# One perceiver layer: first weight in halves with later loads held back, score hand-over by query tile, output stage joined to the value stage

**Profiler page.** One profiled execution on the slowest core, in us unless ns is written; L12 is line 12 of the kernel. 1 busy time (PEld: TensorE's weight loads), 2 busy tenths in 40 slices (PEclk: granted clock), 3 DMA queues, 4 the chain that ended last, 5 costly groups with the idle time before them and its releaser, 6 DMA issues.

```text
span 490.5 us, 5782 instructions
## 1 busy us (share of the span) xinstructions
PE 425.5 (87%) x2278; PEld 333.1 (68%) x2278; DVE 341.7 (70%) x471; ACT 218.9 (45%) x332; POOL 84.1 (17%) x57
## 2 busy tenths in 40 slices
PE   5599999959999999959999673999985967889786
PEld 4488988838888888748888562887762733546573
DVE  4224466958987699695799278023898689999962
ACT  1433465464765334466663701133554234356152
POOL 2720000000000000000001736000000015944800
PEclk8699999998999999979999795999995879999979
DMA  8914055554944466654444202000000000000001
GB/s 317 420 77 152 21 171 192 210 198 173 319 195 171 172 257 257 258 193 151 171 172 171 86 1 86 0 1 0 2 2 0 1 0 0 1 2 23 21 3 43
DMA packets 9099, 57.52 MB, mean 117 GB/s; under 512 B 1008, under 2 KB 1264, under 8 KB 2416
## 3 DMA queue, kind: packets, MB, share of 16 engines
q1 hardware_dynamic: 7200, 43.52, 24.1%
q10 hardware_dynamic: 1872, 13.63, 7.4%
HBM read 56.10 MB, written 1.05 MB: 117 GB/s over the span
## 4 chain that ended last, share of the span: by engine, by line
PE 63%; DVE 22%; ACT 6%; issue 4%; POOL 3%; DMA 2%; SPq 0%; ACTq 0%; DVEq 0%
PE ps L484 19%; PE ps L295 17%; PE ps L507 15%; DVE wst L393 3%; POOL arena L442 3%; DVE wst L1153 2%; DVE wst L392 2%; PE ps L679 2%; DVE wt L1060 2%; DMA wst<-in_xattn_wq 2%; PE ps L494 2%; PE ps L660 2%; PE ps L639 2%; DVE arena L1005 1%; DVE pT L1028 1%
## 5 line engine op out<-in xcount | busy, mean ns | idle before, releaser
L507 PE MATMUL ps<-arena,pT 128*128 128x512 f32 x408 | 100.3, 403 | 5.3 <-DVE pT L1028 5.3
L748 ACT CAST arena<-stage 128x1024 fp32r<-128x1024 f32 x64 | 64.0, 1048 | 82.0 <-PE ps L484 43.1
L484 PE MATMUL ps<-arena 128*128 128x512 f32 (+1 forms) x432 | 93.4, 378 | 0.0
L295 PE MATMUL ps<-arena 128*128 128x512 f32 x336 | 82.8, 409 | 11.2 <-DVE arena L320 5.9
L507 PEld LDWEIGHTS ps<-arena,pT 128*128 128x128 f32 x408 | 77.6, 194 | 21.8 <-DVE pT L1028 6.0
L484 PEld LDWEIGHTS ps<-arena 128*128 128x128 f32 x432 | 77.8, 188 | 14.9
L295 PEld LDWEIGHTS ps<-arena 128*128 128x128 f32 x336 | 66.7, 200 | 26.6 <-issue 6.6
L442 POOL TENSOR_TENSOR arena<-wst,arena 128x2048 fp32r<-128x2048 f32 x7 | 33.5, 4796 | 243.3 <-ACT arena L726 243.3
L320 DVE TENSOR_TENSOR arena<-ps,arena 128x512 fp32r<-128x512 f32 x32 | 21.3, 688 | 65.5 <-ACT arena L314 65.5
L1005 DVE TENSOR_TENSOR arena<-stage,arena 128x1024 fp32r<-128x1024 f32 x32 | 37.7, 1220 | 12.8 <-ACT arena L748 12.8
L314 ACT CAST arena<-ps 128x512 fp32r<-128x512 f32 x32 | 17.9, 591 | 64.1 <-PE ps L295 41.2
(11 more groups left out here) (109 smaller groups left out, 532.1 us busy)
## 6 DMA issues: line engine op xcount, KB each, us to landing
stage<-in_ctxT SPq DMA_DIRECT2D x16, 1024.0 KB, 4.8
stage<-in_ctx SPq DMA_DIRECT2D x16, 1024.0 KB, 4.8
wst<-in_ffn_gate SPq DMA_DIRECT2D x4, 1024.0 KB, 8.7
wst<-in_ffn_up ACTq DMA_DIRECT2D x4, 1024.0 KB, 4.9
wst<-in_ffn_down ACTq DMA_DIRECT2D x4, 1024.0 KB, 5.5
x_sb<-in_x SPq DMA_DIRECT2D x4, 256.0 KB, 3.2
wst<-in_xattn_wq SPq DMA_DIRECT2D x1, 1024.0 KB, 8.3
wst<-in_xattn_wk SPq DMA_DIRECT2D x1, 1024.0 KB, 10.3
```

The source lines that it names most:

```text
L295: last = nc.tensor.matmul(HALF[n][:, m, :], a[u][:, c, m * P:(m + 1) * P], b[v][:, c, :], start=(c == 0 and j == 0), stop=(c == DC - 1 and ...
L484: last = nc.tensor.matmul(S[s % 2][:, q, 0:n], qT[u][:, c, b * L + q * P:b * L + (q + 1) * P], keys[v][:, c, :], start=(c == 0 and j == 0) ...
L507: last = nc.tensor.matmul(PV[:, q, :], pT[u % 2][m][:, t, q * P:(q + 1) * P], vals, start=(u == 0 and t == 0 and j == 0), stop=(u == CPB a ...
L748: nc.scalar.copy(kv[i % 2][0][:, 2 * s:2 * s + 2, :], KSRC[i % 2][:, 2 * s:2 * s + 2, :]).then_inc(kv_hi, 1)
```

**Timings so far.**

| | before |
|---|---|
| median of 3 runs (lowest to highest) | 490.13 us (489.46 to 490.95) |
| profiled execution | 492.32 us |
| its span | 490.5 us |
| mean granted TensorE clock | 0.927 |
| PE busy | 425.5 us (87%) |
| VectorE (DVE) busy | 341.7 us (70%) |
| ScalarE (ACT) busy | 218.9 us (45%) |
| GpSimd (POOL) busy | 84.1 us (17%) |
| chain that ended last | PE 63%, DVE 22%, ACT 6%, issue 4%, POOL 3%, DMA 2% |

**Reference program.**

```python
x = x + xattn(layernorm(x), ctx)       # keys and values: ctx itself, and the layer's own k_new, v_new
x = x + linear_attn(layernorm(x))      # 16 heads of 32, feature maps on q and k, causal, RMS norm
x = x + ffn(layernorm(x))              # ternary weights, 8-bit activations, Hadamard before w_down

def xattn(h, ctx):
    q, k_new, v_new = h @ wq.T, h @ wk.T, h @ wv.T
    k = concatenate([ctx, k_new], axis=1)
    v = concatenate([ctx, v_new], axis=1)
    attn = softmax(q @ k.T / sqrt(512))
    return (attn @ v) @ wo.T
...
def linear_attn(h):
    q, k, v = h @ wq.T, h @ wk.T, h @ wv.T
    ...
    return o @ wo.T
```

**Change tried.** Three groups of edits.

At the head, wq is loaded and rounded in two halves; VectorE subtracts the first half and GpSimd the second in two chunks; wk's load waits for the last tile of x and wv's for wq; five more small matmuls run on PE between the transposes and the first projection.

At the turn from scores to values, the maximum, the exponent, the transposes, the split and the first value product are done for one query tile at a time.

At the output, the weights wo, wq, wk, wv of the two projections go to places of their own and are loaded from SyncE's queue during batch 1's value stage; batch 0's result is transposed and split inside batch 1's value stage; the product with wo, the layer norm, and its transposes are interleaved by tile. GpSimd subtracts in chunks of 512 columns, VectorE takes wv. The steps of the FFN's weight quantisation move one block earlier.

```diff
-            for n, w in enumerate((xwq, xwk, xwv)):
-                sp.dma_start(wst[:, n, :], w).then_inc(w_loaded[n], 16)
+            for n in range(2):
+                cols = slice(n * 2 * D, (n + 1) * 2 * D)
+                sp.dma_start(wst[:, 0, cols], xwq[:, cols]).then_inc(wq_loaded[n], 16)
+            sp.wait_ge(x_loaded[T4 - 1], 16)
+            sp.dma_start(wst[:, 1, :], xwk).then_inc(w_loaded[1], 16)
+            sp.wait_ge(wq_loaded[1], 16)
+            sp.dma_start(wst[:, 2, :], xwv).then_inc(w_loaded[2], 16)
...
             for i in range(2, 32):
                 load_item(i)
+                if i == 26:
+                    sp.wait_ge(scores, 2 * (2 + B * CPB))
+                    sp.dma_start(wo_raw.rearrange("p c e -> p (c e)"), xwo).then_inc(wo_loaded, 16)
+                if i == 29:
+                    sp.wait_ge(pT_full, parts(1, 3))
+                    sp.dma_start(awk_raw.rearrange("p c e -> p (c e)"), awk).then_inc(awk_loaded, 16)
+            sp.wait_ge(val_lo, 2 * (2 * CPB - 1))
+            sp.dma_start(stage[:, 0, :, :].rearrange("p r d -> p (r d)"), awq).then_inc(awq_loaded, 16)
+            sp.wait_ge(val_lo, 2 * 2 * CPB)
+            sp.dma_start(stage[:, 1, :, :].rearrange("p r d -> p (r d)"), awv).then_inc(awv_loaded, 16)
...
-            weight_low(0, 0, w0)
...
+            pool.wait_ge(wq_hi, 2)
+            for c in (2, 3):
+                nc.gpsimd.tensor_tensor(w0[1][:, c, :], XSRC[0][:, c, :], raw(w0[0][:, c, :]), ALU.subtract)\
+                    .then_inc(wq_lo_pool, 1)
...
             transpose_round(pe, 0, h_ready, 0)
+            stay_warm(5, 7)
+            round_banks(pe, 1, range(4), fresh=0)
             pe.wait_ge(w_lo, 1)
-            round_banks(pe, 1, range(4), fresh=0)
...
-                transpose_probs(b, 0)
-                for u in range(PU):
+                transpose_probs(b, 0, (0,))
+                transpose_probs(b, 0, (1,))
+                weigh(b, 0, (0,))
+                transpose_probs(b, 1)
+                weigh(b, 0, (1,))
+                for u in range(1, PU):
                     if u + 1 < PU:
                         transpose_probs(b, u + 1)
                     weigh(b, u)
...
+                    if b and u == 5:
+                        acc_transposes(0)
+
+            pe.wait_ge(wo_lo, DC)
+            wo_product(0)
+            acc_transposes(1)
+            wo_product(1)
+            wo_product(2)
+            h_transposes(0)
+            wo_product(3)
+            pe.wait_ge(awv_lo, 1)
+            pe.wait_ge(ht_lo, 1)
+            round_banks(pe, N1, (0,))
+            h_transposes(1)
+            round_banks(pe, N1, (1,))
+            pe.wait_ge(ht_lo, 2)
+            round_banks(pe, N1, (2, 3))
+            pe.wait_ge(awq_lo, DC)
+            round_banks(pe, N1 + 1, range(4))
+            pe.wait_ge(awk_lo, DC)
...
-                exponent(b, 0)
+                exponent(b, 0, (0,))
+                probs_high(b, 0, (0,))
+                exponent(b, 0, (1,))
+                probs_high(b, 0, (1,))
                 exponent(b, 1)
-                values_high(b, 1)
-                probs_high(b, 0)
+                values_high(b, 1, (0,))
...
-                maxima(b)
-                values_low(b, 0)
-                weights_step(16 * b + CPB - 1)
-                probs_low(b, 0)
-                values_low(b, 1)
+                last = 1 + CPB * (b + 1)
+                raw_scores(last, (0,))
+                maximum(b, 0)
+                values_low(b, 0, (0,))
+                raw_scores(last, (1,))
+                maximum(b, 1)
+                probs_low(b, 0, (0,))
+                values_low(b, 0, (1,))
+                probs_low(b, 0, (1,))
+                values_low(b, 1, (0,))
```

More of the change, by code:

```diff
@@ L30 @@
 PU = CPB + 1
+PN = PU + 1
 def perceiver_layer(nc, x, ctx, ctxT, consts, small, xwq, xwk, xwv, xwo, awq, awk, awv, awo,
@@ L76, in perceiver_layer @@
         w1 = slot(W1_SLOT)
-        kT = slot(HT_SLOT)
+        wo = slot(Q_SLOT)
+        kT = [[vn[v][:, 2 * b:2 * b + 2, :].rearrange("p a (h n) -> p (a h) n", n=L) for v in range(2)] for b in range(B)]
         kv = [w1, w0]
@@ L147, in perceiver_layer @@
         out_stored = sem("out_stored")
+        wo_loaded = sem("wo_loaded")
+        awq_loaded = sem("awq_loaded")
+        awv_loaded = sem("awv_loaded")
+        awk_loaded = sem("awk_loaded")
+        wo_hi = sem("wo_hi")
+        wo_lo = sem("wo_lo")
+        awq_hi = sem("awq_hi")
+        awq_lo = sem("awq_lo")
+        awv_hi = sem("awv_hi")
+        awv_lo = sem("awv_lo")
+        awk_hi = sem("awk_hi")
+        awk_lo = sem("awk_lo")
+        acc_full = sem("acc_full")
+        kt_hi = sem("kt_hi")
+        kt_lo = sem("kt_lo")
+        o_full = sem("o_full")
+        ht_full = sem("ht_full")
+        ht_hi = sem("ht_hi")
+        ht_lo = sem("ht_lo")
         pool_init = sem("pool_init")
@@ L157, in perceiver_layer @@
         lo_done = sem("lo_done")
+        wq_loaded = [sem(f"wq_loaded{n}") for n in range(2)]
+        wq_hi = sem("wq_hi")
+        wq_lo_dve = sem("wq_lo_dve")
+        wq_lo_pool = sem("wq_lo_pool")
         w_hi = sem("w_hi")
@@ L250, in perceiver_layer @@
                   (PX, None, w0, None)]
-        HALF = [half[n] for n in (0, 1, 0, 1, 1, 0, 1, 0, 1, 0, 0)]
-        N1, N2 = 4, 10
+        HALF = [half[n] for n in (0, 1, 0, 1, 0, 1, 0, 0)]
+        N1, N2 = 4, 7
         Q1T, K1T = w0, w1
@@ L264, in splits_before @@
             return sum(4 for r in ROUNDS[:n] if r[0] not in (PX, PR))
-        def xupds_before(n):
-            return sum(4 for r in ROUNDS[:n] if r[0] == PX)
         def banks_free(pe, n, m):
[L270 to L282, removed]
+            if n in (2, 3):
+                pe.wait_ge(lo_done, splits_before(n - 2) + m + 1)
+            elif n == N2 - 1:
+                pe.wait_ge(v1_done, m + 1)
         def split(pe, n):
@@ L331, in tile_stats @@
             else:
[L332 to L333 removed]
+                if which == 1:
+                    dve.wait_ge(o_full, t + 1)
+                else:
+                    dve.wait_ge(full, fulls_before(n) + t + 1)
+                bank = OUTB[t] if which == 1 else t
+                nc.vector.tensor_tensor(x_sb[:, t, :], x_sb[:, t, :], ps[:, bank, :], ALU.add).then_inc(x_upd, 1)
                 dve.wait_ge(x_upd, T4 * (which - 1) + t + 1)
@@ L487, in score, with transpose_probs, weigh @@
                     last.then_inc(scores, 1)
-            def transpose_probs(b, u):
-                pe.wait_ge(probs_ready, PU * b + u + 1)
+            def transpose_probs(b, u, tiles=range(QT)):
+                pe.wait_ge(probs_ready, parts(b, u, tiles[-1]))
                 for t in range(KT if u < CPB else 2):
-                    for q in range(QT):
+                    for q in tiles:
                         block_of = sraw[:, u, q, t * P:(t + 1) * P] if u < CPB else oraw[:, b, q, t * P:(t + 1) * P]
-                        last = nc.tensor.transpose(TPb[u % 2][:, t, q * P:(q + 1) * P], block_of, ident)
+                        last = nc.tensor.transpose(tp_of(u, q)[:, t, :], block_of, ident)
                 last.then_inc(pT_full, 1)
-            def weigh(b, u):
-                pe.wait_ge(pT_lo, PU * b + u + 1)
-                if u == 0 and b:
+            def weigh(b, u, tiles=range(QT)):
+                pe.wait_ge(pT_lo, parts(b, u, tiles[-1]))
+                if u == 0 and b and tiles[0] == 0:
                     pe.wait_ge(a_norm, QT)
@@ L514, in totals, with acc_transposes, wo_product, h_transposes @@
                 nc.tensor.matmul(TOT, ones[:, :], asum[:, :], start=True, stop=True).then_inc(ffn_tot, 1)
+            def acc_transposes(b):
+                pe.wait_ge(a_norm, QT * (b + 1))
+                pe.wait_ge(ffn_sum, 3)
+                for t in range(QT):
+                    for c in range(DC):
+                        last = nc.tensor.transpose(ACCT[b][:, c, t * P:(t + 1) * P], acc[:, QT * b + t, c * P:(c + 1) * P], ident)
+                last.then_inc(acc_full, 1)
+            def wo_product(m):
+                b, q0 = m // QT, m % QT * P
+                pe.wait_ge(kt_lo, b + 1)
+                for c in range(DC):
+                    for j, (u, v) in enumerate(PASS):
+                        last = nc.tensor.matmul(ps[:, OUTB[m], :], kT[b][u][:, c, q0:q0 + P], wo[v][:, c, :],
+                                                start=(c == 0 and j == 0), stop=(c == DC - 1 and j == 2))
+                last.then_inc(o_full, 1)
+            def h_transposes(b):
+                for t in range(QT):
+                    pe.wait_ge(h_ready, T4 + QT * b + t + 1)
+                    for c in range(DC):
+                        last = nc.tensor.transpose(HTT[b][:, c, t * P:(t + 1) * P], h_sb[:, QT * b + t, c * P:(c + 1) * P], ident)
+                last.then_inc(ht_full, 1)
             split(pe, 2)
@@ L730, in load_unit, with item_high @@
```

(82 more changed lines are left out.)

126 lines of the change are left out of this document (77 added, 49 removed).

**Outcome.** New time over old: 0.9341, so faster.

The changed kernel takes 458.69 us (457.54 to 459.02 in 4 runs) against 490.54 us of the kernel before in runs beside it: a ratio of 0.9341, 95% interval 0.9305 to 0.9378, so 31.9 us less.

What follows compares the result with a forecast made beforehand. PE was taken to bound the kernel from its first projection to the end of the value products. Gains of 33.5 us, less 1 for VectorE, gave 490.1 - 32.5 = 457.6 us; likeliest 457.5, range 449 to 467.

Steps and rivals of the forecast that it cites:

- The head: Start to first projections: they should begin near 11.5 instead of 17.95 us, 6.5 us gained, which PE keeps.
- The turns from scores to values: Scores' end to second value product, both batches: tile 0's maximum and exponent run beneath tile 1's scores, 5 us each.
- The output stage: Between 270.42 and 303.71 us: batch 0's products cover batch 1's normalisation and layer norm; 17 of 33.3 us remain, 16 gained.
- The forecast's 14 us of PE's own work: Output stage: the 48 output matmuls and the transposes need some 14 us.
- The clock term: The 120 matmuls after the output stage, 29.53 us: 1 us comes back if PE has not stood still before.
- The forecast's own prices: Per matmul: 0.246 us in the 120 after the output stage, against 0.228 for twenty-four in a value product.
- the 1 us that was taken off for VectorE: Batch 1's value stage: 1 us deducted from the gain because VectorE is close to its limit there.
- the feared way to a slower kernel: VectorE's smaller pieces eat the turns' 10 us and late loads stall PE at head and output: about 495 us; slower 0.02.

Runs made afterwards that it cites:

- the six other kernels: The six follow-up experiments, variants of the changed kernel or the kernel before; their stretch behind the first feature map took 157.3 to 158.1 us.

**Why the prediction was right: the total held, the shares of the three stages did not.**

The forecast was 457.5 us in a range of 449 to 467; 458.69 was measured. Its core was that PE bounds the kernel from the first projection to the end of the value products, so that time in which PE stands still is time gained. That is what happened. The main cause of the measured outcome is the shorter output stage between the last value product and the linear attention: 62.8 us before, 42.1 after, with PE idle for 14.75 us of it before and 0.9 after. With the old output stage put back, and the new head and turns kept, the kernel took 477.5 us, 18.8 of the 31.9 us gained.

The head was forecast at 6.5 us, with the first weight landed by about 8 us because the loads behind it are held back. This step failed. The projections began 4.35 us earlier, and 5.7 us earlier they ended; the weight's second half was taken up at 11.20 us, the whole of it at 11.39 before. With the holding back alone undone it was taken up at 11.15, and the projections ended at 46.73 instead of 46.85 us. The gain of the head comes from what follows the landing: from the landing to the first matmul were 6.6 us (1.9 of ScalarE, 4.5 of GpSimd), and they are 2.4, since ScalarE rounds the first half while the second lands, and VectorE and GpSimd subtract a part each. The other 1.3 us are the 144 matmuls of the projections themselves, 33.25 us instead of 34.56, at a granted clock of 0.99 instead of 0.95; whether the five small matmuls put in ahead of them did this was not tried. That the head's gain is kept behind it was right for the most part: with the whole old head the kernel took 464.6 us, and the linear attention started 4.7 us later.

The turns from scores to values were forecast at 5 us each. Up to the second value product they are 5.5 and 5.4 us shorter, so the mechanism and the size were right there. What failed is that PE keeps it: 3.8 and 2.3 remain, and with both old turns put back the linear attention started 6.5 us later. Two things took the rest. The first is VectorE, for whose limit the forecast took off 1 us. The change moves one of its steps for the FFN weights from inside the turn to behind it, and the shorter turn leaves less time for the steps that stood there already. With three comparisons and two sums for these weights cut to 64 columns, batch 0's second to fourth value product took 12.69 us instead of 14.48, and 12.70 before the change; the value stages were 1.8 and 0.9 us shorter. The second is the output edits' own cost: with the old output stage put back, batch 1's value stage took 57.6 us instead of 60.0, and its turn gave 4.7 us. Of these 2.4 us eight transposes that moved in are 0.87; by the timeline the rest is a sum that stands one block earlier and meets its load, and GpSimd's subtraction of the output weight beside VectorE's.

The output stage was forecast at 16 us of the 33.3 to the next projections, and 1 us from the clock in the 120 matmuls after it; it gave 20.7 in all, 18.3 net of the 2.4 that its edits cost in batch 1's value stage. In the changed kernel 17.6 us pass from the last value product to the point at which 108 of these matmuls are left; twelve are done within it, 2.7 us, so 14.9 us remain of 33.3, not 17. The forecast's 14 us of PE's own work were right (13.95); it left 3 us of standing, and 0.9 is there. The clock term was mis-sized: 29.53 - 24.52 - 2.72 = 2.3 us, with a granted clock of 0.92 in that stretch before and 1.00 after. The forecast's own prices, 0.246 and 0.228 us a matmul, give 2.2. Over the whole span PE's busy time fell by 9.8 us, far more than the 1 us that the forecast gave the clock; the rest of it lies in the gains at the borders, which the forecast priced at the fast rate. The forecast saw the overlap and missed that some of the 33.3 us were not the order of the work: the last tile's normalisation took 4.71 us beside GpSimd, and ScalarE's copies stood 3.6 us behind a load that waited for the same GpSimd instructions. With these waits alone undone in the kernel before, it took 484.3 us and the stage was 7.7 us shorter. The change removes them along with the rest.

So the total came out because the errors cancel, which is luck: less than forecast at the head and at the turns, 0.8 and 4.0 us at the landmarks, and 3.7 more at the output, with the 1 us that was taken off for VectorE. Of the feared way to a slower kernel, VectorE's smaller pieces and late loads, little showed: PE waited for no load at the output, and VectorE waited 0.66 us for one FFN weight in batch 1's value stage. The forecast's price for that way, about 495 us, does not follow from its terms: 457.6 with 10, 8.31 and twice 8.31 added is 492.5.

What stays open: the 156 us behind the first feature map, which the change leaves as they are, are 1.3 us shorter than before and 1.3 to 2.1 shorter than in the six other kernels. Their granted clock is 0.93 in the changed kernel and 0.91 to 0.92 in the others, but why was not tried.

**What to carry to other kernels.**

Where one engine bounds a stage and stands still at its borders, fill the border with work that is ready: a finished batch's next products cover the other batch's normalisation, and one tile's exponents run under the other tile's scores. Before counting a border's idle time as a matter of order, look for instructions in it that run many times their usual length, or an engine whose queue stands behind a load that it only issues; those cost 7.7 us of the stage here, 6.3 of the total, and could be had with one wait put in and one load moved down. The changed kernel still holds a case of the second kind: in batch 1's value stage ScalarE stands 2.76 us behind the issue of an FFN weight's load. After a gain, look at which engine ends last directly behind it: of the 10.9 us that the turns gained up to the second value product 6.0 were left, and cutting five of VectorE's side steps short gave 2.6 back.

**What the runs showed of the hardware.**

A VectorE normalisation of 128x512 took 4.71 us when GpSimd's subtraction had begun 0.07 us before it, and 0.55 us without; it ended at 297.50, where GpSimd's first 128x2048 subtraction had taken about 4.6 us from 292.72. With that subtraction in chunks of 512 columns the one normalisation beside it took 1.49 us (first the four chunks in the timeline, then the normalisation in the chain, which counts to the next step):

```profile
274.10 5.65 POOL L520 TENSOR_TENSOR arena<-awk_raw,arena 128x512 fp32r<-128x512 f32 x4
```

```profile
274.16 1.50 DVE acc L379
```

The Trainium skill, page "SBUF — State Buffer", section "Who interferes with whom", says that a VectorE instruction in one of its two-port modes contends with GpSimd for a port pair, which the one that issues first holds for its whole instruction while the other one blocks. Which mode the normalisation ran in no run here shows; the lengths agree, 4.71 and 1.49 us beside pieces of GpSimd's work of 4.6 and 1.4 us. The Trainium skill says on the same page and in the same section ("SBUF — State Buffer") that a VectorE instruction with two inputs in SBUF contends with a GpSimd instruction that reads SBUF. This trace agrees: the value blocks' subtractions, 2.35 us a pair, took 4.09 us beside GpSimd in the changed kernel.

Holding back two loads of 1 MB did not let the one ahead of them land sooner (11.20 and 11.15 us), though a tile of x ahead of both was taken up 1.2 us earlier. Between 5 and 7 us the loads moved 227 GB/s with the first weight in halves and the others held, 194 in halves and nothing held, and 380 in the kernel before, with whole loads; whether the halves' smaller pieces are the reason was not tried.

The same 48 matmuls took 12.9 us at a granted clock of 0.85 in the kernel before and 11.2 us at 1.00 with only the head and the turns changed, though PE had just waited 2.9 us in both.
